# Swapping the order of scores and transposed scores, and of copy and exponential, in a transformer layer

**Profile.** One profiled execution on the slowest core, in us unless ns is written; L12 is line 12 of the kernel. 1 busy time (PEld: TensorE's weight loads), 2 busy tenths in 40 slices (PEclk: granted clock), 3 DMA queues, 4 the chain that ended last, 5 costly groups with the idle time before them and its releaser, 6 DMA issues.

```text
span 1479.6 us, 28242 instructions
## 1 busy us (share of the span) xinstructions
PE 1302.6 (88%) x9810; PEld 639.7 (43%) x9810; DVE 966.5 (65%) x1813; ACT 759.6 (51%) x980; POOL 459.9 (31%) x712
## 2 busy tenths in 40 slices
PE   3455668999999999999999999999999999999998
PEld 1121233444454545444454545445453545444554
DVE  6554575776757685776858586776858586764351
ACT  1235545564646455565646555565646555555421
POOL 4134241424324141423324241423324141423100
PEclk9666769999999999999999999999999999999999
DMA  3110302113030302113030302113030402111200
GB/s 109 58 60 16 113 21 79 50 54 94 23 119 23 125 16 100 42 48 101 23 119 17 132 16 93 49 36 113 16 126 16 132 16 85 42 55 43 74 15 15
DMA packets 69265, 91.86 MB, mean 62 GB/s; under 512 B 11180, under 2 KB 40460, under 8 KB 69132
## 3 DMA queue, kind: packets, MB, share of 16 engines
q1 hardware_dynamic: 69132, 90.04, 18.6%
HBM read 36.97 MB, written 25.69 MB: 42 GB/s over the span
## 4 chain that ended last, share of the span: by engine, by line
PE 52%; DVE 16%; issue 9%; ACT 6%; POOL 1%; DMA 1%; SPq 1%; DVEq 1%; ACTq 0%; POOLq 0%
PE psC L1089 16%; PE psV L1037 9%; PE psC L1073 5%; PE psC L1102 4%; PE psA L944 4%; PE psV L1053 3%; PE psA L962 3%; DVE rm_diag L760 3%; DVE rm_off L753 2%; DVE rm_off L750 2%; PE psB L1019 2%; PE psA L954 2%; DVE rm_off L751 2%; ACT diag L504 2%; DVE y L607 1%
## 5 line engine op out<-in xcount | busy, mean ns | idle before, releaser
L496 ACT ACTIVATE probs<-psB,exp_scale 128x1024 f32<-128x1024 f32 x320 | 357.1, 1116 | 232.5 <-PE psB L1019 231.2
L1089 PE MATMUL psC<-h1h,w 128*128 128x512 f16 x1024 | 390.5, 381 | 7.9 <-issue 7.9
L1089 PE MATMUL psC<-h1l,w 128*128 128x512 f16 x1024 | 388.1, 379 | 0.0
L428 POOL TENSOR_SCALAR_AFFINE_SELECT diag<-diag 128x1024 f32<-128x1024 f32 x128 | 144.7, 1131 | 535.3 <-ACT diag L504 535.3
L420 POOL TENSOR_SCALAR_AFFINE_SELECT probs<-probs 128x256 f32<-128x256 f32 (+1 forms) x448 | 197.9, 455 | 352.3 <-ACT probs L496 352.3
L504 ACT ACTIVATE diag<-psA 128x1024 f32<-128x1024 f32 x128 | 131.2, 1025 | 216.7 <-PE psA L962 216.1
L962 PE MATMUL psA<-kS,qS 64*128 64x128 f16 (+2 forms) x1792 | 134.3, 255 | 99.1 <-DVE rm_off L751 40.2
L750 DVE TENSOR_REDUCE rm_off<-psA 128x2 f32<-128x768 f32 x128 | 122.1, 954 | 101.7 <-PE psA L962 101.7
L807 DVE SCALAR_TENSOR_TENSOR h2l<-psC,h2h 128x512 f16<-128x512 f32 x128 | 87.7, 685 | 153.7 <-ACT h2h L529 153.6
L1089 PEld LDWEIGHTS psC<-h1h,w 128*128 128x128 f16 x1024 | 99.7, 97 | 148.9 <-issue 61.2
L760 DVE TENSOR_REDUCE rm_diag<-diag 128x8 f32<-128x1024 f32 x128 | 154.6, 1208 | 7.8 <-POOL diag L428 7.8
(11 more groups left out here) (133 smaller groups left out, 1693.3 us busy)
## 6 DMA issues: line engine op xcount, KB each, us to landing
outs<-osum SPq DMA_DIRECT2D x64, 256.0 KB, 2.1
x_in<-in_L_attn_x SPq DMA_DIRECT2D x16, 512.0 KB, 8.2
qS<-qkh SPq DMA_DIRECT2D x32, 256.0 KB
kS<-qkh SPq DMA_DIRECT2D x32, 256.0 KB, 2.4
att<-outs SPq DMA_DIRECT2D x32, 256.0 KB
rsum<-recips SPq DMA_DIRECT2D x32, 256.0 KB
x<-in_L_attn_x SPq DMA_DIRECT2D x16, 512.0 KB, 7.1
out<-x SPq DMA_DIRECT2D x32, 256.0 KB, 2.2
```

The costliest lines, as they stand in the source:

```text
L496: act.activation(probs[:, slot(par, u), :, :], psB[:, :, :], ACT.Exp, scale=exp_scale[:, 0:1]).then_inc(s_exp, 1)
L1089: last = pe.matmul(c_bank(KF + m), w1[:, k, m * P:(m + 1) * P], h1[part][:, k, :], start=(k == 0 and part == 0), stop=(k == KF - 1 and par ...
```

**Timings so far.**

- median of 3 runs: 1481.44 us (1480.69 to 1482.51)
- the profiled execution: 1481.34 us
- its span: 1479.6 us
- granted TensorE clock, mean of the span: 0.955
- PE busy: 1302.6 us (88%)
- DVE busy: 966.5 us (65%)
- ACT busy: 759.6 us (51%)
- POOL busy: 459.9 us (31%)
- chain that ended last, by engine: PE 52%; DVE 16%; issue 9%; ACT 6%; POOL 1%

**Reference program.**

```python
def layer(x):                        # 16 rows of 512 x 256
    x = x + attention(layernorm(x))
    return x + ffn(layernorm(x))

# attention
q, k, v = (split_heads(x @ W + b) for W, b in ((Wq, bq), (Wk, bk), (Wv, bv)))
att = einsum('bhtd,bhsd->bhts', q, k) * (1.0 / sqrt(Dh))
att = softmax(where(causal, att, -inf), axis=-1)
y = merge_heads(einsum('bhts,bhsd->bhtd', att, v)) @ Wo + bo
return (y - mean(y)) * rsqrt(var(y) + EPS) * gamma + beta

# ffn: k0, k1, k2 are booleans that stand for +1 and -1
h = relu(s0 * (concatenate([x, -x], -1) @ sign(k0))) * 2     # 1024 features
h = relu(s1 * (h @ sign(k1))) * 2                            # 1024 features
return s2 * (h @ sign(k2))                                   # 256 features
```

**Change tried.** In each unit TensorE issues the transposed scores of row `b` ahead of the scores of row `a`, and ScalarE makes the exponentials of row `b` ahead of the copy of the diagonal of row `a`. GpSimd's order (the mask of the copy first, then that of the exponentials) and VectorE's stay as they were, and so do all semaphores.

```diff
@@ -539,10 +539,10 @@   (ScalarE)
                     for u in range(NS):
                         if step == UNIT_AT[u]:
+                            if b is not None:
+                                exp(b, 1 - par, u)
                             if a is not None and u % 5 in (0, 2):
                                 diagonal(a, heads(u // 5, u % 5 // 2))
-                            if b is not None:
-                                exp(b, 1 - par, u)
@@ -1115,10 +1115,10 @@   (TensorE)
                     for u in range(NS):
                         if step == UNIT_AT[u]:
+                            if b is not None:
+                                scores_t(b, 1 - par, u)
                             if a is not None:
                                 scores(a, par, u)
-                            if b is not None:
-                                scores_t(b, 1 - par, u)
```

**Forecast.** The prediction took TensorE to bound the twelve full rows and a serial chain of engines the first rows. Near zero in the full rows plus 4 to 7 us in the ramp gave 1486 us, 0.3% slower, range 1478 to 1494 us.

**Outcome.** The kernel now needs 0.69% less time.

| | before | after |
|---|---|---|
| median | 1481.07 us (4 runs) | 1471.12 us (4 runs) |
| ratio after / before | | 0.9931, 95% interval 0.9914 to 0.9948 |
| span of the profiled execution | 1479.6 us | 1469.4 us |
| mean granted TensorE clock | 0.955 | 0.958 |

The kernel is about 10 us faster. ScalarE copies the row maxima of one batch row to mT once in each iteration; these 16 copies are used here as row marks. The difference between the two spans then divides as follows.

The account below looks back on a forecast made before the run.

Parts of the forecast that it names:

- The sum for the full rows: In the twelve full rows, gains and new waits at TensorE's scores and transposed scores were to sum to near zero.
- the x transposes: Full rows: off-diagonal scores end about 0.2 us later, so transposes behind VectorE's maxima wait 2 to 3 us more.
- waits for the copy of the diagonal: Full rows: new TensorE waits for ScalarE's later copy were to take back about 6.5 us.
- the wait of the transposed scores for the exponential: Full rows: this TensorE wait, 6.5 us before the change, was to go.
- The gain of 2 to 3 us at the long maximum (L753): Full rows: transposed scores, about 0.2 us, fill part of the scores' 17.5 us wait for VectorE, gaining 2 to 3 us.
- The ramp: First rows, little or no feed-forward work: units form a serial chain, and the later copy costs 4 to 7 us more.
- the copy to come 0.9 us later in each diagonal unit: First rows: copy 0.9 us later; 0.3 to 0.5 us per diagonal unit remains after what earlier transposed scores hide.
- The way to the other side: Full rows: VectorE sets scores' start, waits shrink 8 us, about 1477 us; chance of faster by over 0.2%: 0.19.

**Why the prediction was wrong.**

The prediction said 1486 us, slower by 0.3%, with a range of 1478 to 1494 us; the kernel took 1471.12 us, 0.69% less than before.

**Main cause of the outcome.** In the twelve full rows, in which every engine has work of all kinds, 7.24 us were gained, most of them by one chain late in each row. ScalarE stood idle until the transposed scores of units 14 and 16 (off-diagonal ones, late among the 20 units of a row) were in psB, their one buffer. Issued first in their clusters, they come about 0.2 us sooner, twice. The first exponential is followed by ScalarE's copy of the transposed z, VectorE's low part of it and TensorE's first feed-forward layer: the third block of attention outputs starts at 60.18 us from the row mark (ScalarE's copy of the row maxima, once in each batch row), not 60.58. The second starts a queue of ScalarE without a gap, at whose end VectorE waits for h1h (a copy of a first-layer result) and TensorE, ahead of unit 19, for VectorE: the exponential starts at 62.91 instead of 63.52 us and those scores at 69.87 instead of 70.48 us, 0.60 us sooner. About 0.18 of the 0.60 us came from another place, just ahead of unit 14: the mask of a diagonal by GpSimd, which now has its copy later, no longer runs during VectorE's layer norm, whose four steps took 1.37 us instead of 2.30, and ScalarE's next copy of a feed-forward result came 0.48 us sooner, so that VectorE's low part of it and the z transposes behind it came 0.18 us sooner. With only units 14, 16 and 17 swapped the kernel took 1472.49 us and the full rows 992.94 us, against 991.90 us with all 20 and 999.14 us with none; with all units but 14 and 16 swapped the full rows took 997.00 us. The rest of the 10 us lies ahead of the full rows (2.3 us) and behind them (0.7 us).

**The sum for the full rows was "near zero": the step that failed.** It priced only waits that stand directly at TensorE's scores and transposed scores. Of these it had much right: the x transposes wait 2.6 us more (forecast 2 to 3 us), waits for the copy of the diagonal are new with 5.2 us (forecast about 6.5), and the wait of the transposed scores for the exponential fell by 4.3 of the 6.3 us. It had left out ScalarE's waits for psB, 231.2 us in the page before. (Their total says little: it is 367.4 us in the page after, as the exponential is now what ScalarE takes first.) Some of that idle time starts a chain that ends at TensorE, by way of VectorE's queue. The 10.2 us that scores waited for the short maximum (L751), mostly ahead of unit 19, were not in the sum at all, and they went to zero; nor were the 2.1 us that the z transposes wait less.

**The gain of 2 to 3 us at the long maximum (L753), the wait of the scores of unit 10 in the middle of the row.** That wait grew instead, from 17.5 to 19.9 us. The transposed scores did slip into it, but VectorE set its end, and VectorE was later by 0.30 us there: the scores of unit 10 start at 42.19 us from the row mark, not 41.89. One step of VectorE ahead of this maximum took 0.77 us instead of 0.47, since GpSimd's mask of the exponentials now began 0.14 us ahead of it and not behind. A wait that another engine ends takes in everything that was won ahead of it. The swap of the diagonal units alone gave nothing (1480.59 us, ratio 1.0006): what it won early in the row ended in this stall, and later in the row it added waits for the copy.

**The ramp, the first rows with little feed-forward work, was to cost 4 to 7 us: the second step that failed.** Between the first and the third row mark the kernel was 2.1 us shorter. The step took the copy to come 0.9 us later in each diagonal unit. But the transposed scores and the exponential no longer wait behind the scores, so that in the serial stretch they run ahead while the scores still wait. In the first such row after the change, the transposed scores of unit 0 were issued at 101.12 us and their exponential began at 101.55 us, while the scores waited until 103.23 us for the load of kS; their copy began at 103.66 us, 7.94 us from the row mark against 8.10 us before. Waits of TensorE for the copy in this stretch fell from 8.3 to 6.3 us, those for the short maximum from 17.3 to 9.5 us, while those for the exponential rose from 6.6 to 15.7 us. That the running ahead is what gained the 2.1 us is not shown: with only units 14 and 16 swapped the same stretch was 2.3 us shorter, and with the diagonal units alone 1.7 us longer.

**The way to the other side** that the prediction named, VectorE setting when scores may start, gave 1477 us. It named the engine that ends the waits, but it expected the gain at the long maximum, where there was none, and did not have ScalarE's queue, where the larger part of it starts.

**Why the two halves belong together.** ScalarE ends first what it takes first, and TensorE's next cluster must ask for that first. With TensorE swapped and ScalarE not, the waits for the exponential rose to 31.6 us in the full rows and the kernel took 1502.70 us; with only the off-diagonal units of TensorE swapped it took 1504.21 us. With only the diagonal units swapped on both engines, the waits went over to the copy (16.7 us) and the time was the same. The prediction's sum let the new waits for the copy cancel those for the exponential that go, and they nearly did (5.2 us against 4.3); that the two orders have to be changed together it did not say. ScalarE's half alone was not measured. The Trainium skill says in "Trainium Architecture — The Big Picture", section "Inside one NeuronCore", that the engines have instruction streams of their own, run in parallel and synchronize only through semaphores. The runs agree, as far as they bear on it: with the same instructions and semaphores, and only the order within the streams of TensorE and ScalarE changed, the kernels took from 1471.12 to 1504.21 us.

**What stays open.** The gain of 1.36 us between the last two row marks and the 0.66 us given back behind the last one were not looked into. At the first row mark, before any unit holds both kinds of scores, the kernels already differ by 1.6 us (94.43 to 96.06 us, and 99.69 us in one), so that small gains of the ramp can't be told from that in single profiles. How VectorE and GpSimd hinder each other was not tested by a run of its own; it is read from their durations alone.

**What to carry to other kernels.**

When one engine serves two chains in turn, put first the work whose consumer stands idle for it and has a full queue behind, and give the consumer the same order: here TensorE's half alone cost 22 us where both halves gained 10. To price such a swap, don't stop at the waits of the bounding engine: follow each earlier start through the queue of the next engine until it ends at a wait of the bounding one, or at a stall that some other engine ends and that takes the gain in. Look too at which instructions of VectorE and GpSimd come to run side by side. Three swapped units of 20 gave 6.2 of 7.2 us, so the late part of the row behind its last long stall is where to look.

**What the runs showed of the hardware.**

The clock of TensorE can turn a small stall into a larger one. In the kernel with the off-diagonal units alone TensorE was idle for about 2 us ahead of unit 10 (1.98 us in the trace), and in four of twelve full rows the granted clock then fell: it was 1.00 up to 891.40 us, 1.2 us behind the stall, and 0.67 on average in the 5.10 us after that, so part of them ran at the lower of its two levels, 1.2 instead of 2.4 GHz. Matmuls of 512 columns took 0.63 us there and 0.38 us elsewhere, and such a row took 1.64 us longer than its like (85.18 against 83.54 us). The other eight full rows had the same stall and no such fall, and behind the stalls of 1.66 us in the kernel after the clock stayed at 1.00. The Trainium skill states, in "TensorE: Matmul & The Clock Gate", section "What's actually happening", that a monitor sets the clock gate by how busy TensorE has been recently. The trace agrees, in that the fall came right behind the longest idle time of the row; that not every row with that stall showed a fall is not explained here.

VectorE and GpSimd can slow each other when they run side by side. VectorE's step L601 (two tensors read, one written) took 0.47 us in all twelve full rows of the kernel before, where it began 0.14 us ahead of GpSimd's mask of the exponentials, and 0.77 us in all twelve after, where it began 0.14 us behind it; the mask took 0.82 us in the first case and 0.64 us in the second. Four steps L607 took 2.30 us with GpSimd's mask of a diagonal running during them and 1.37 us without it. So a change on ScalarE, which feeds GpSimd, moved VectorE's work by 0.3 us one way and 0.9 us the other.
